# Adding gathers, row sums on ScalarE and a split down product in a Trainium2 kernel of one core

## The edit

Each step issues three plain gathers into three tiles, for the lags d of the three picked pairs. Two more gathers, for the mirrored lags, add their rows inside the transfer to tiles 0 and 1; each is issued by GpSimd after it has waited for the plain gather into that tile. VectorE forms three weighted sums in place of five. The weights and lags are worked out in another chain of small operations. ScalarE copies the transposed x2n in eight pieces, each with its row sums, in place of one copy and a reduction on VectorE; VectorE's low part of it comes in two halves. The down product on TensorE is split in two, with the eight transposes of the fold between its halves; base products and the inverse transform change places, and VectorE's low part of foT and the weights move ahead of the statistics. The diff, cut to its core:

```diff
@@ -40,7 +40,8 @@
 SCORE = KEY ** -0.5
 HB = 8
 NB = H // HB
-GATHERS = 5
+GATHERS = 3
+LAGS = 5
 
 
 GROW, SIGN, PHASE, SHIFT = range(4)
@@ -616,7 +617,7 @@
         pT = sb("pT", [P, 2, 4, P], F16)
         osb = sb("osb", [P, M])
         cb = sb("cb", [P, HALF + 1])
-        gb = sb("gb", [P, GATHERS, L])
+        gb = sb("gb", [P, 4, L])
         x2 = sb("x2", [P, 2, L])
         x2n = sb("x2n", [P, L])
         xT = sb("xT", [P, 2, 2, IC, P], F16)
...
@@ -640,17 +641,20 @@
         mhalf = sb("mhalf", [P, 1])
         m8 = sb("m8", [P, 8])
         i8 = sb("i8", [P, 8], U32)
-        lag = sb("lag", [P, GATHERS], U32)
-        mir = sb("mir", [P, 3])
+        best = sb("best", [P, 2, 3])
+        lag = sb("lag", [P, LAGS], U32)
         own = sb("own", [P, 2])
         notown = sb("notown", [P, 2])
-        keep = sb("keep", [P, 4])
-        idx = sb("idx", [P, GATHERS], U32)
+        neither = sb("neither", [P, 1])
+        mine = sb("mine", [P, 2, 2])
+        others = sb("others", [P, 2, 2])
+        single = sb("single", [P, 2])
+        pick = sb("pick", [P, 2, 3])
+        idx = sb("idx", [P, LAGS], U32)
         rowbase = sb("rowbase", [P, 1], U32)
-        val = sb("val", [P, 6])
         nv0 = sb("nv0", [P, 1])
-        e6 = sb("e6", [P, 6])
-        wsum = sb("wsum", [P, 1])
+        e3 = sb("e3", [P, 3])
+        wsum = sb("wsum", [P, 3])
         rsum = sb("rsum", [P, 2])
         wf = sb("wfac", [P, 2, 8])
 
...
@@ -784,11 +789,21 @@
                     dma_upto(pool, doubled, r, u, 1, 32)
                     upto(pool, "x2_ready", r, u, 0)
                     upto(pool, "vals_ready", r, u, 1)
-                    G.tensor_tensor(idx[:, :], lag[:, :], rowbase[:, :].broadcast_to([P, GATHERS]), ALU.add)
+                    G.tensor_tensor(idx[:, 0:GATHERS], lag[:, 0:GATHERS], rowbase[:, :].broadcast_to([P, GATHERS]), ALU.add)
                     pool.drain()
                     for s in range(GATHERS):
                         G.indirect_dma_start(gb[:, s], None, twice[(u + 1) % 2],
                                              bass.IndirectOffsetOnAxis(ap=idx[:, s:s + 1], axis=0)).then_inc(gathered[s], 16)
+                    for s in range(2):
+                        if isinstance(r, int):
+                            pool.wait_ge(gathered[s], 16 * (2 * r + u + 2))
+                        else:
+                            pool.wait_ge(gathered[s], r * 32 + 16 * (u + 2))
+                        G.tensor_tensor(idx[:, 3 + s:4 + s], lag[:, 3 + s:4 + s], rowbase[:, :], ALU.add)
+                        pool.drain()
+                        G.indirect_dma_start(gb[:, s], None, twice[(u + 1) % 2],
+                                             bass.IndirectOffsetOnAxis(ap=idx[:, 3 + s:4 + s], axis=0),
+                                             compute_op=ALU.add).then_inc(mirrored[s], 16)
                 if has(r, u, 3):
                     a = (u + 3) % 2
 
...
@@ -826,7 +841,7 @@
             def step(r, u):
                 if has(r, u, 1):
                     upto(act, "vals_ready", r, u, 1)
-                    A(e6[:, :], val[:, :], ACT.Exp, bias=nv0[:, :], accum_out=wsum[:, :]).then_inc(S["wexp_done"], 1)
+                    A(e3[:, :], pick[:, 1], ACT.Exp, bias=nv0[:, :], accum_out=wsum[:, 0:1]).then_inc(S["wexp_done"], 1)
                 if at(r, u, 0):
 
                     act.wait_ge(half_loaded, 48)
...
@@ -893,8 +908,12 @@
 
                     upto(act, "base_done", r, u, -1)
                     upto(act, "t3_done", r, u, 1)
-                    A(xT[:, t, 0].rearrange("p c h -> p (c h)"), tr[:, :, :].rearrange("p a b -> p (a b)"), ACT.Copy)\
-                        .then_inc(S["xT_hi"], 1)
+                    upto(act, "sc_ready", r, u, 0)
+                    for b in range(2):
+                        for c in range(4 * b, 4 * b + 4):
+                            last = A(xT[:, t, 0, c], tr[:, b, (c % 4) * P:(c % 4 + 1) * P], ACT.Copy,
+                                     accum_out=xsum[:, c:c + 1])
+                        last.then_inc(S["xT_hi"], 1)
             steps(act, step)
 
         @block.vector
...
@@ -939,10 +956,7 @@
                         ALU.mult, ALU.add).then_inc(S["out_ready"], 1)
                 if has(r, u, 0):
 
-                    V.tensor_reduce(xsum[:, :], tr[:, :, :].rearrange("p a (c h) -> p (a c) h", h=P), axis=AX, op=ALU.add)\
-                        .then_inc(S["xsum_ready"], 1)
-
-                    dve.drain()
+                    upto(dve, "xT_hi", r, u, 0, 2)
                     V.tensor_tensor(xkq[:, :, :], kq[:, :, :].rearrange("p c e -> p e c"),
                                     xsum[:, :].unsqueeze(1).broadcast_to([P, E, IC]), ALU.mult)
                     dve.drain()
...
@@ -951,32 +965,36 @@
 
                     V.tensor_copy(nk[:, :], n1[:, (u + 1) % 2])
                     dve.drain()
+                if has(r, u, 1):
+
+                    t = (u + 1) % 2
+                    upto(dve, "wexp_done", r, u, 1)
+                    stt(wsum[:, 1:2], wsum[:, 0:1], 2.0, e3[:, 2:3], ALU.mult, ALU.subtract)
+                    dve.drain()
+                    ts(wsum[:, 2:3], wsum[:, 1:2], 1.0, None, ALU.add)
+                    dve.drain()
+                    V.reciprocal(rsum[:, 0:1], wsum[:, 2:3])
+                    dve.drain()
+                    V.tensor_tensor(rsum[:, 1:2], rsum[:, 0:1], nk[:, 0:1], ALU.mult)
+                    dve.drain()
+                    ts(wf[:, t, 0:3], e3[:, :], rsum[:, 1:2])
+                    ts(wf[:, t, 3:4], rsum[:, 1:2], 1.0, None, ALU.add)
+                    V.tensor_copy(wf[:, t, 4:5], nk[:, 1:2])
+                    dve.drain().then_inc(S["wf_ready"], 1)
+                if has(r, u, 2):
+                    upto(dve, "foT_hi", r, u, 2)
+                    V.tensor_tensor(foT[:, 1].rearrange("p c h -> p (c h)"), tr[:, :, :].rearrange("p a b -> p (a b)"),
+                                    foT[:, 0].rearrange("p c h -> p (c h)"), ALU.subtract).then_inc(S["foT_lo"], 1)
                 if has(r, u, 3):
                     a = (u + 3) % 2
                     dma_upto(dve, k_loaded, r, u, 3)
                     stats(kt[:, a], st, mv, c1[:, a], "stats1")
-                if has(r, u, 1):
-
-                    t = (u + 1) % 2
-                    upto(dve, "wexp_done", r, u, 1)
-                    V.reciprocal(rsum[:, 0:1], wsum[:, :])
-                    dve.drain()
-                    V.tensor_tensor(rsum[:, 1:2], rsum[:, 0:1], nk[:, 0:1], ALU.mult)
-                    dve.drain()
-                    ts(wf[:, t, 0:6], e6[:, :], rsum[:, 1:2])
-                    ts(wf[:, t, 6:7], e6[:, 5:6], rsum[:, 1:2], 1.0, ALU.mult, ALU.add)
-                    V.tensor_copy(wf[:, t, 7:8], nk[:, 1:2])
-                    dve.drain().then_inc(S["wf_ready"], 1)
                 if has(r, u, 0):
 
                     upto(dve, "mean_done", r, u, 0)
                     V.tensor_reduce(soft[:, 0:1], mean[:, :], axis=AX, op=ALU.max)
                     dve.drain()
                     ts(soft[:, 1:2], soft[:, 0:1], -SCORE).then_inc(S["smax_done"], 1)
-                if has(r, u, 2):
-                    upto(dve, "foT_hi", r, u, 2)
-                    V.tensor_tensor(foT[:, 1].rearrange("p c h -> p (c h)"), tr[:, :, :].rearrange("p a b -> p (a b)"),
-                                    foT[:, 0].rearrange("p c h -> p (c h)"), ALU.subtract).then_inc(S["foT_lo"], 1)
                 if at(r, u, -2):
 
                     dve.wait_ge(down_hi, 1)
...
@@ -991,23 +1009,24 @@
                     stt(hs[:, :].rearrange("p (e r) -> p e r", e=E), hps[:, :].rearrange("p (e r) -> p e r", e=E),
                         soft[:, 3:4], ex8[:, :].unsqueeze(2).broadcast_to([P, E, R]), ALU.mult, ALU.mult)\
                         .then_inc(S["hs_ready"], 1)
+                if at(r, u, -1):
+
+                    dve.wait_ge(w_hi, 1)
+                    stt(w16[:, 1, WH:IC], half[:, :, :], scale[:, 0:1], w16[:, 0, WH:IC],
+                        ALU.mult, ALU.subtract).then_inc(w_lo, 1)
                 if has(r, u, 1):
                     t = (u + 1) % 2
                     upto(dve, "acc0_done", r, u, 1)
-                    for s in range(GATHERS):
-                        if s == LOW_PARTS_AT and at(r, u, -1):
-
-                            dve.wait_ge(w_hi, 1)
-                            stt(w16[:, 1, WH:IC], half[:, :, :], scale[:, 0:1], w16[:, 0, WH:IC],
-                                ALU.mult, ALU.subtract).then_inc(w_lo, 1)
-                        if s == LOW_PARTS_AT:
+                    for s in (2, 0, 1):
+                        if s == 0:
                             low_parts(r, u)
+                        landed = mirrored[s] if s < 2 else gathered[s]
                         if isinstance(r, int):
-                            dve.wait_ge(gathered[s], 16 * (2 * r + u + 2))
+                            dve.wait_ge(landed, 16 * (2 * r + u + 2))
```

(103 more changed lines are left out.)

## The computation

```python
h = tok_ref(log_dt, Lambda, x, 1024)               # (64, 128, 1024)

xn = layernorm(h)                                   # attention part
f = rfft(xn)
corr = irfft(f * conj(f), n=1024)
weights, delay = top_k(corr, 6)
w = softmax(weights)
h = h + sum_k w[k] * roll(xn, -delay[k])            # rows gathered at their lags

x = layernorm(h)                                    # feed-forward part
base = x @ W_org.T
coeffs = softmax((x.mean(rows) @ Wq.T) @ keys.T / sqrt(128))
h = h + base + sum_e coeffs[e] * (x @ down[e]) @ up[e]
```

## Baseline

| what | value |
|---|---|
| time, median of 3 runs | 2172.6 us (2168.28 to 2173.11) |
| profiled execution: its time / its span | 2169.25 us / 2167.4 us |
| busy share of the span: PE, DVE, ACT, POOL | 89%, 86%, 37%, 38% |
| 600 to 1100 us of the tower: PE, DVE, ACT, POOL busy | 487.77, 437.92, 154.40, 220.70 us of 500 |
| granted TensorE clock from 400 us on | 1.00 |
| weighted sums x<-gb,wfac,x (L1009) | x320, mean 1629 ns |
| row sums xsum<-tr (L942), from 600 to 2100 us | x53, mean 1214 ns |
| xn (ACT L859) / odd (POOL L802) | 1236 ns / 1545 ns |
| gathers gb<-k_twice,idx | x320, median 7.2 us from issue to landing |

### Its profile

How to read it: one execution, slowest core, us unless ns; L and a number is a source line. 1 busy time by engine, 2 the same in 40 slices (tenths; PEclk the granted TensorE clock), 3 DMA queues, 4 the chain that set the end, 5 groups by cost and what they waited for, 6 DMA issues and landing times.

```text
span 2167.4 us, 32865 instructions
## 1 busy us (share of the span) xinstructions
PE 1928.2 (89%) x10644; PEld 1115.5 (51%) x10644; DVE 1853.5 (86%) x3587; ACT 796.6 (37%) x1435; POOL 828.6 (38%) x913
## 2 busy tenths in 40 slices
PE   0467537999999999999999999999999999999998
PEld 0455423555555555555555555555555555555553
DVE  8999758888888888888888888888888888888874
ACT  6699832332333323333233332233323333233321
POOL 3000042444444444444444444444444444444431
PEclk9999858999999999999999999999999999999999
DMA  5277764555555545555555545555555555555542
GB/s 217 86 217 230 208 237 165 185 190 188 174 194 192 173 177 177 181 194 191 187 174 194 188 168 181 180 183 194 184 185 183 194 186 170 180 180 185 184 156 78
DMA packets 120071, 394.80 MB, mean 182 GB/s; under 512 B 12272, under 2 KB 12656, under 8 KB 119920
## 3 DMA queue, kind: packets, MB, share of 16 engines
q1 hardware_dynamic: 73968, 226.73, 29.3%
q0 software_dynamic: 46080, 167.79, 24.2%
HBM read 260.25 MB, written 134.22 MB: 182 GB/s over the span
## 4 chain that ended last, share of the span: by engine, by line
PE 31%; DVE 28%; DVEq 11%; issue 6%; POOL 5%; ACT 4%; DMA 2%; POOLq 0%; ACTq 0%
DVE x L1009 11%; PE acc L1086 11%; PE hps L1079 7%; PE acc L1094 4%; PE fe L1103 4%; PE tr L1117 3%; POOL pw L808 3%; DVEq L1011 2%; DVE st L914 2%; DVE x L938 2%; DVEq L916 2%; DMA gb<-k_twice,idx 2%; DVEq L1052 2%; DVE foT L978 2%; PE fe L1111 2%
## 5 line engine op out<-in xcount | busy, mean ns | idle before, releaser
L1086 PE MATMUL acc<-w,xT 128*128 128x512 f16 x3072 | 693.8, 379 | 0.0
L1009 DVE SCALAR_TENSOR_TENSOR x<-gb,wfac,x 128x1024 f32<-128x1024 f32 x320 | 521.3, 1629 | 27.8 <-DMA gb<-k_twice,idx 14.0
L1086 PEld LDWEIGHTS acc<-w,xT 128*128 128x128 f16 x3072 | 301.0, 99 | 320.0
L790 POOL DMA_INDIRECT gb<-k_twice,idx x320 | 307.8, 962 | 154.2 <-issue 154.2
L1094 PE MATMUL acc<-u,hT 128*128 128x512 f16 x1536 | 352.2, 379 | 1.9 <-DVE u L1022 1.0
L1079 PE MATMUL hps<-d,xT 128*128 128x512 f16 x1536 | 344.7, 381 | 9.9 <-DVE xT L1049 9.9
L1079 PEld LDWEIGHTS hps<-d,xT 128*128 128x128 f16 x1536 | 145.7, 98 | 204.0 <-DVE xT L1049 33.5
L1094 PEld LDWEIGHTS acc<-u,hT 128*128 128x128 f16 x1536 | 149.9, 98 | 156.6 <-DVE hT L926 1.4
L886 ACT ACTIVATE x2n<-x,n 128x1024 f32<-128x1024 f32 x64 | 79.4, 1240 | 382.2 <-POOL n L820 382.2
L582 PE MATMUL ps_k<-wav,wp 128*128 128x256 f32 x512 | 130.6, 419 | 77.9 <-DVE wp L566 77.9
L1103 PE MATMUL fe<-fwd,foT 128*128 128x256 f16 x1536 | 181.5, 276 | 10.4 <-DVE foT L978 9.7
(11 more groups left out here) (186 smaller groups left out, 2609.0 us busy)
## 6 DMA issues: line engine op xcount, KB each, us to landing
k_twice<-kt SPq DMA_DIRECT2D x128, 512.0 KB, 3.5
k_rows<-kst SPq DMA_DIRECT2D x64, 512.0 KB, 6.4
kt<-k_rows SPq DMA_DIRECT2D x64, 512.0 KB, 3.2
kb<-k_rows SPq DMA_DIRECT2D x64, 512.0 KB, 6.4
out<-x SPq DMA_DIRECT2D x64, 512.0 KB, 3.3
gb<-k_twice,idx POOLq DMA_INDIRECT x320, 7.2
wa<-in_w_re SPq DMA_DIRECT2D x16, 256.0 KB, 2.8
wb<-in_w_im SPq DMA_DIRECT2D x16, 256.0 KB, 3.0
```

Source lines behind the costliest of these rows:

```text
L790: G.indirect_dma_start(gb[:, s], None, twice[(u + 1) % 2], bass.IndirectOffsetOnAxis(ap=idx[:, s:s + 1], axis=0)).then_inc(gathered[s], 16)
L1009: last = stt(x2[:, t], gb[:, s], wf[:, t, s:s + 1], x2[:, t], ALU.mult, ALU.add)
L1086: m = mm(acc[:, o], x[:, a, c], w16[:, b, c, o * 512:(o + 1) * 512], start=c == 0 and (a, b) == (0, 0), stop=False, skip_group_check=True)
```

## A guess before measuring

TensorE, 97.5% busy, was taken as the bound, with a nearly slack-free ring through every engine setting the pace; a step of about 33.5 us, 5 us more, over some 60 steps adds 300 us: 2470 us, range 2330 to 2580.

## Timing with the edit

Slower: a run takes 45.2% more time than it did.

The kernel takes 3152.5 us (median of 4 runs, 3149.1 to 3160.2) where the kernel before took 2172.1 us. The ratio is 1.452, 95% interval 1.449 to 1.456: 980 us more, or about 15.8 us for each of some 62 steps.

What follows compares the result with a forecast made beforehand.

Steps and rivals of the forecast that it cites:

- a ring of dependent work: Through every engine, from one step's lags to the next: hardly any slack, 29.1 us idx to idx before the change.
- the price of the adding gathers: On GpSimd, each adding gather costs idx, drain and issue, about 1.4 + 1.0 us, leaving GpSimd free at 12.4.
- its two largest uncertainties: The first gather's landing, and the cost of a second idx and drain before each adding gather.
- idx to the first gather's landing: Start of the step: first gather issued at 1.4 us after idx, landed at 7.6.
- to GpSimd's n: From the first landing at 7.6 us through two adding gathers until GpSimd is free at 12.4: 4.8 us.
- to the end of the last weighted sum: GpSimd's n, xn, odd, pw to 17.7 us, transposes and copies to 19.8, VectorE's last two sums to 22.4.
- to the next idx: From the last weighted sum to the next idx: 9.8 us before, plus about 1.3, so 11.1.
- one step: The whole ring, idx to idx: about 33.5 us, 5 us more than the average.
- the wait for the first gather: GpSimd waits for the first gather's landing, 6.2 us after issue, before an adding one; everything behind on its queue waits too.
- taking some 4.5 us of work off VectorE: Per step, VectorE loses two weighted sums (1.63 us each) and the row-sum reduction (1.21 us).
- the copies and the small operations: Eight ScalarE copies with row sums and a longer chain of small VectorE operations add about 1.3 us a step.
- The side named as the rival: Quick adding gathers, GpSimd slack kept, TensorE closes its 2.5% of gaps: about 2135 us; faster by over 0.2%: 0.09.

## Afterwards

### Why the prediction was right about the direction and wrong about the size

The kernel took 3152.5 us; the forecast was 2470 us, with 2330 to 2580 as its range, and slower at 0.89. The main cause of the loss is the drain (`pool.drain()`) that the change puts on GpSimd ahead of each of its two adding gathers: while gathers are under way, a drain lasts until all of them have landed. In the step read from the trace of the kernel after, GpSimd sat idle 3.1 and 5.3 us at the two drains, and each time went on 0.7 to 0.9 us after the last gather under way had landed. With only these two drains gone (all five indices formed at once) the kernel took 2535.9 us, 617 us less. With two drains put between the gathers of the kernel before, and nothing else, it went from 2171 to 2824.5 us.

The forecast added up one turn of a ring of dependent work: GpSimd forms the gather indices (idx), the gathers land, GpSimd comes to n, its next operation, VectorE ends the last weighted sum, and the next idx follows. The step that failed is the price of the adding gathers in that sum: "Each adding gather costs idx, drain and issue, about 1.4 + 1.0, so GpSimd is free at 12.4". The 1.4 was read off the kernel before, where the drain comes while no gather is under way; the forecast named this cost as one of its two largest uncertainties, but no side of it had the drain wait for a landing. That what is under way decides shows in a run with GpSimd's work in another order: where the plain gathers had landed before the first drain, the idle time there was 1.0 us. The pieces of the ring are these (us; the last column is the kernel without the two drains):

| piece of the ring | forecast | after | no drains |
|---|---|---|---|
| idx to the first gather's landing | 7.6 | 8.4 | 7.5 |
| to GpSimd's n | 4.8 | 11.7 | 3.7 |
| to the end of the last weighted sum | 10.0 | 10.4 | 10.4 |
| to the next idx | 11.1 | 13.7 | 13.0 |
| one step | 33.5 | 44.2 | 34.6 |

Each entry is a difference of two times in a timeline, in the kernel after for example 1832.45 - 1820.78 = 11.7; the 13.7 is taken from the sums that end at 1798.7 to the idx at 1812.36. The second piece was off by 6.9 of the 10.7 us by which the step was off, and it is the term that was mis-sized. It holds the wait for the third plain gather, which no wait in the code asks for, and the wait for the first adding one.

What held: that the ring from lags to lags has hardly any slack in the kernel before, so that what is put into it comes out in the time (two drains in it brought n 10.2 us later, and a step took 10.5 us more); that the wait for the first gather and all that stands behind it on GpSimd would lengthen it; and that taking some 4.5 us of work off VectorE would not make up for that (no run has this relief alone). Without the two drains the kernel is only 66 us above the forecast, in part by luck: the way to n was then shorter than forecast (3.7 us against 4.8) and the way from the last sum to the next idx longer (13.0 against 11.1).

What was too small besides: the way from the last sum to the next idx, 13.7 us where 11.1 were forecast. To the 9.8 us of before the forecast added 1.3 for the copies and the small operations, which took 0.7 (read with five plain gathers in place), and nothing for TensorE being late. In the kernel after, x2n (the second layer norm's result) is ready at 1802.8, yet TensorE starts to transpose it at 1806.0, 3.2 us later. Of this, 1.2 us were there at full clock too, with five plain gathers in place. The rest goes by the trace with the clock, which no run varied by itself: TensorE idled some 14 us in the step, its clock stood at 0.52 when the base products resumed, and 12 matmuls of 512 columns that take 2.75 us at full clock took 5.28. The Trainium skill, "TensorE: Matmul & The Clock Gate", Part 1, gives 426.7 ns from start to start of such a matmul at half clock and 215.7 at full. By that rule 12 of them take, as an estimate, 5.1 and 2.6 us; the trace agrees, with weight loads 0.43 us apart in this stretch.

The side named as the rival was that GpSimd's later work keeps its slack and TensorE closes its gaps, for 2135 us. It needed the adding gathers to be issued quickly; they were not, and without the drains, where each followed its wait within 0.2 us, the kernel still took 2535.9 us. Even with five plain gathers in place of them, the rest of the change took 2284.0 us (1.053 of before, 1.051 to 1.054), since it lengthens the ring by 1.8 us a step.

Against a run of the kernel before at 2171.0 us the loss is 981.5 us. Put in one after the other, its parts are: the rest of the change 113 us, the gathers placed behind the first one's landing, less the two weighted sums saved, 204 us, the adding kind 48 us, the drains 617 us. Apart from the first, each part rests on single runs. The parts depend on each other: with the drains in place, the adding kind is worth 202 us (3152.5 against 2950.9). Moving GpSimd's other work of the step (n, odd and pw) ahead of the adding gathers, drains kept, still gave 3017.4 us: GpSimd's held-up work no longer sets the end of the sums there, the two landings one after the other do. What stays open is how the 1.8 us a step of the rest of the change split between the new order on TensorE, the eight copies and the lag operations; the trace puts about 1.2, 0.3 and 0.4 on them, and no run separates them.

### What to carry to other kernels

Price a drain by what is under way on its engine at that place, not by what the same instruction cost elsewhere: on GpSimd, with gathers in flight, it cost what was left of their 4.3 to 7.6 us to landing. Form everything that later transfers need, indices above all, before the first of them is issued. And before trading a busy engine's work for a dependent transfer, find the ring that sets the step: here some 4.5 us off busy VectorE did not pay for putting one landing of 6 to 7 us into the ring, as the kernel took 2535.9 us against 2171 even with both drains gone.

### What the runs showed of the hardware

- A drain on GpSimd waits for the landing of gathers it has issued itself: 3.1 to 6.1 us of idle time in the steps read, ending 0.7 to 0.9 us after the last landing, for plain and adding gathers alike. With the gathers landed before it, the idle time was 1.0 us; without a drain 0.15 us. In the step read from the kernel after, a load of 512 KB that SyncE had issued at 1820.78 landed 4.3 us later, at 1825.1, and GpSimd went on at 1824.05: there the drain did not wait for the other queue.
- An adding gather of 512 KB lands 6.7 us after its issue where a plain one in the same place, behind a drain, lands after 4.6. Its record on GpSimd is 1.88 us long in place of 1.25 there, and 1.57 in place of 0.96 without the drains (all medians of 128).
- A VectorE sum with two inputs in SBUF and a GpSimd operation that reads SBUF slow each other: with n, odd and pw moved ahead of the adding gathers, the sum beside odd and pw took 1.62 us and pw 2.24, where they take 1.28 and 1.26 apart. In the kernel before the sums took 1.63 on average, in the kernel after 1.28. The Trainium skill, "SBUF — State Buffer", "SBUF: two separate sides", has such a pair of operations contend for one shared pair of ports; the trace agrees in that both are longer where they overlap, and no run varied the operands to test the ports.
